# Rewriting the order lists and PSUM banks of a two-layer transformer block on eight cores

### Which function is being tuned?

```python
x = x + layernorm(linear_attention(layernorm(x)))     # 16 heads of 8, causal, elu+1 features, rope
y = layernorm(x)
for l in range(2):                                    # DEPTH
    h = shift_token(y)
    q, k, v = split(h @ wqkv[l], 3)                   # 8 heads of 64
    q, k = rotary_xpos(l2norm(q) * qs[l], l2norm(k) * ks[l])
    y = y + local_attention(q, k, v) @ wo[l]          # windows of 64: own and the one before
    h = layernorm(shift_token(y)) * lg[l] + lb[l]
    a, g = split(h @ w1[l] + b1[l], 2)
    y = y + (a * gelu(g)) @ w2[l] + b2[l]
x = x + layernorm(y)
```

### What does the change do?

All five lists are written anew: each step is there once, as before, with the same instructions and loads. The order within the lists and the banks of TensorE's steps differ. Parts of the diff with the end of TensorE's and ScalarE's lists and the start of GpSimd's:

```diff
 "tensor":
...
-        pt:031@20 o:031@23 h2t:100@0 ot:031@1 qkt:101@36 wo:031@2 s:101@01 ot:130@7 sh:011@6 w1:100@65 w1:110@70
-        wo:130@4 h2t:011@2 sh:110@1 w1:031@23 pt:101@41 w1:041@63 w1:051@42 qkt:111@15 w1:120@47 s:111@56 o:101@23
-        w2:011@1 h2t:110@3 h:111@5 pt:111@47 ot:101@0 qkv:121@213 qkv:131@063 w2:100@1 o:111@45 w1:130@21 wo:101@4
-        qkt:121@32 ot:111@7 s:121@56 w1:140@43 wo:111@7 w1:150@20 qkt:131@72 w2:110@3 sh:101@4 s:131@01 pt:121@26
-        o:121@45 pt:131@60 ot:121@3 o:131@12 h2t:101@7 wo:121@0 ot:131@1 w1:101@53 wo:131@0 sh:111@6 w1:111@10
-        w1:121@54 h2t:111@7 w2:101@4 w1:131@26 w1:141@07 w1:151@45 w2:111@0
+        ot:031@6 qkt:101@13 wo:031@7 h2t:100@6 s:101@45 ot:130@2 wo:120@1 sh:011@0 wo:130@1 pt:101@16 h2t:011@4
+        sh:110@3 o:101@67 w1:031@51 w1:041@23 w1:051@40 w1:100@53 w2:011@4 w1:110@06 h:111@1 qkt:111@24 w1:120@53
+        qkv:121@021 s:111@34 ot:101@1 qkv:131@651 pt:111@24 h2t:110@7 wo:101@0 o:111@23 qkt:121@04 ot:111@3 w1:130@10
+        w1:140@75 s:121@23 wo:111@1 w2:100@7 qkt:131@47 sh:101@0 pt:121@16 s:131@23 w1:150@61 o:121@67 w2:110@4
+        ot:121@1 pt:131@72 o:131@34 wo:121@6 ot:131@7 h2t:101@5 wo:131@4 sh:111@3 w1:101@10 w1:111@71 w1:121@51
+        h2t:111@5 w2:101@4 w1:131@05 w1:141@72 w1:151@07 w2:111@5
 "scalar":
...
-        o:130 guess:111 exps:101 h2t:011 gelu:031 gelu:100 pt:101 gelu:110 gelu:041 gelu:051 qkt:111 gelu:120 exps:111
-        h:111 h2t:110 o:101 sq:121 v:121 guess:121 sq:131 pt:111 v:131 guess:131 gelu:130 qkt:121 o:111 gelu:140
-        gelu:150 qkt:131 exps:121 pt:121 exps:131 pt:131 o:121 h2t:101 o:131 gelu:101 gelu:111 gelu:121 h2t:111
-        gelu:131 gelu:141 gelu:151
+        o:130 exps:101 pt:101 h2t:011 gelu:031 gelu:041 gelu:051 gelu:100 gelu:110 h:111 qkt:111 gelu:120 sq:121 v:121
+        guess:121 o:101 exps:111 sq:131 pt:111 h2t:110 guess:131 v:131 qkt:121 o:111 gelu:130 gelu:140 exps:121
+        qkt:131 pt:121 gelu:150 exps:131 pt:131 o:121 o:131 h2t:101 gelu:101 gelu:111 gelu:121 h2t:111 gelu:131
+        gelu:141 gelu:151
 "gpsimd":
-        r_in:000 r_in:010 slots:000 r_in:001 ar:000 ar:010 future:000 aq:000 ar:020 slots:010 aq:010 r_in:011
-        masks:000 tables:000 ar:030 aq:020 lower:000 r_attn:000 slots:020 add_mid:000 aq:030 ar:001 slots:030
-        r_mid:000 ar:011 slots:001 aq:001 r_attn:010 ar:021 add_mid:010 norms:000 normalize:000 slots:011 r_mid:010
+        r_in:000 r_in:010 r_in:001 ar:000 slots:000 ar:010 slots:010 aq:000 ar:020 future:000 r_in:011 aq:010
+        tables:100 slots:020 ar:030 aq:020 lower:000 r_attn:000 ar:001 aq:030 add_mid:000 tables:000 slots:030
+        r_mid:000 slots:001 masks:000 aq:001 ar:011 slots:011 ar:021 r_attn:010 add_mid:010 norms:000 normalize:000
...
```

More of the change, by code:

```diff
@@ L142 @@
-        wo:130@4 h2t:011@2 sh:110@1 w1:031@23 pt:101@41 w1:041@63 w1:051@42 qkt:111@15 w1:120@47 s:111@56 o:101@23
-        w2:011@1 h2t:110@3 h:111@5 pt:111@47 ot:101@0 qkv:121@213 qkv:131@063 w2:100@1 o:111@45 w1:130@21 wo:101@4
-        qkt:121@32 ot:111@7 s:121@56 w1:140@43 wo:111@7 w1:150@20 qkt:131@72 w2:110@3 sh:101@4 s:131@01 pt:121@26
-        o:121@45 pt:131@60 ot:121@3 o:131@12 h2t:101@7 wo:121@0 ot:131@1 w1:101@53 wo:131@0 sh:111@6 w1:111@10
-        w1:121@54 h2t:111@7 w2:101@4 w1:131@26 w1:141@07 w1:151@45 w2:111@0
+        yt:000@5 aqkv:000@0 yt:010@5 aqkv:010@7 aqkv:020@3 cu:000@5 yt:001@4 aqkv:030@1 at:000 cu:010@3 as:000@6420
@@ new lines @@
+        at:010 cu:020@7 ao:000@6 yt:011@1 as:010@5024 at:020 aqkv:001@3 ao:010@5 awo:000@4 cu:030@3 as:020@5217 at:030
+        aqkv:011@6 aqkv:021@5 as:030@3240 ao:020@6 cu:001@7 h:000@1 ao:030@3 at:001 awo:010@0 qkv:000@542 qkv:010@130
+        aqkv:031@7 cu:011@2 as:001@6045 qkt:000@65 h:010@4 s:000@56 at:011 qkv:020@310 ao:001@2 qkt:010@74 as:011@6215
+        s:010@34 pt:000@61 ao:011@7 o:000@56 qkv:030@127 ot:000@6 pt:010@35 wo:000@4 qkt:020@65 o:010@34 s:020@56
+        awo:001@1 ot:010@3 cu:021@4 wo:010@0 qkt:030@27 sh:000@5 at:021 pt:020@13 s:030@67 h2t:000@2 o:020@34 cu:031@5
@@ new lines @@
+        as:021@2410 w1:000@73 pt:030@62 w1:010@41 w1:020@70 at:031 h:001@6 o:030@23 ot:020@1 qkv:001@673 w2:000@2
+        ao:021@4 h:100@5 as:031@4703 qkv:100@614 ot:030@5 wo:020@2 qkv:011@345 wo:030@1 ao:031@0 qkv:110@267
+        qkt:100@15 qkt:001@07 s:100@56 awo:011@4 sh:010@7 s:001@01 pt:100@56 qkt:011@37 o:100@56 h2t:010@7 ot:100@0
+        s:011@12 w1:030@63 qkt:110@70 w1:040@65 pt:001@74 w1:050@05 s:110@67 w2:010@5 h:011@0 h:110@1 o:001@23
+        wo:100@5 qkv:120@017 pt:110@45 qkv:021@375 ot:001@6 o:110@12 pt:011@64 wo:001@0 o:011@12 qkv:130@563 ot:110@4
@@ new lines @@
+        ot:011@1 qkt:120@04 wo:011@1 qkv:031@472 s:120@56 qkt:021@27 sh:001@0 s:021@34 qkt:130@75 wo:110@2 pt:120@57
+        h2t:001@3 s:130@01 pt:021@26 w1:001@34 sh:100@7 w1:011@67 w1:021@52 qkt:031@36 o:120@45 w2:001@2 s:031@34
+        h:101@2 o:021@01 qkv:101@257 pt:031@63 ot:021@0 pt:130@46 ot:120@3 wo:021@0 o:031@45 o:130@67 qkv:111@250
+        ot:031@6 qkt:101@13 wo:031@7 h2t:100@6 s:101@45 ot:130@2 wo:120@1 sh:011@0 wo:130@1 pt:101@16 h2t:011@4
+        sh:110@3 o:101@67 w1:031@51 w1:041@23 w1:051@40 w1:100@53 w2:011@4 w1:110@06 h:111@1 qkt:111@24 w1:120@53
@@ L149 @@
         ln_in:000 norm_in:000 ln_in:010 norm_in:010 ln_in:001 arope:000 norm_in:001 phi:000 arope:010 den:000
[L150 to L167, removed]
+        arope:020 phi:010 ln_in:011 qslot:000 den:010 phi:020 norm_in:011 mask:000 arope:030 qslot:010 den:020
@@ new lines @@
+        mask:010 arope:001 phi:030 qslot:020 ln_attn:000 den:030 norm_attn:000 mask:020 qslot:030 arope:011 ln_mid:000
+        phi:001 mask:030 norm_mid:000 den:001 arope:021 h:000 ln_attn:010 qslot:001 norm_attn:010 ss:000 phi:011
+        rope:000 ln_mid:010 ss:010 mask:001 den:011 norm_mid:010 rope:010 h:010 max:000 qslot:011 arope:031 rope:020
+        ss:020 mask:011 max:010 o:000 ss:030 phi:021 wo:000 rope:030 o:010 max:020 ln_attn:001 den:021 wo:010
+        norm_attn:001 sh:000 ln_ffn:000 qslot:021 norm_ffn:000 phi:031 max:030 h2t:000 o:020 ln_mid:001 den:031
@@ new lines @@
+        mask:021 norm_mid:001 gate:000 gate:010 h:001 o:030 gate:020 qslot:031 ss:001 w2:000 rope:001 h:100 mask:031
+        ss:100 wo:020 rope:100 ss:011 wo:030 rope:011 rope:110 ss:110 max:100 sh:010 ln_attn:011 ln_ffn:010 max:001
+        norm_ffn:010 norm_attn:011 o:100 h2t:010 max:011 ln_mid:011 gate:030 gate:040 norm_mid:011 gate:050 w2:010
+        max:110 h:011 h:110 wo:100 o:001 ss:120 rope:120 ss:021 o:110 rope:021 o:011 wo:001 ss:130 rope:130 wo:011
+        rope:031 max:120 sh:001 ss:031 ln_ffn:001 max:021 norm_ffn:001 wo:110 h2t:001 max:130 sh:100 gate:001 gate:011
@@ new lines @@
+        ln_ffn:100 gate:021 o:120 w2:001 max:031 h:101 norm_ffn:100 o:021 ss:101 rope:101 o:031 wo:021 o:130 rope:111
+        wo:031 ss:111 max:101 wo:120 sh:011 ln_ffn:011 wo:130 norm_ffn:011 h2t:100 h2t:011 sh:110 o:101 gate:031
+        gate:041 gate:051 w2:011 gate:100 ln_ffn:110 gate:110 h:111 gate:120 norm_ffn:110 ss:121 max:111 rope:121
+        ss:131 wo:101 o:111 h2t:110 rope:131 max:121 wo:111 gate:130 w2:100 gate:140 ln_out:000 sh:101 ln_ffn:101
+        max:131 gate:150 norm_out:000 o:121 w2:110 ln_out:010 o:131 wo:121 norm_ffn:101 wo:131 h2t:101 sh:111
@@ L168 @@
+        ln_ffn:111 gate:101 gate:111 norm_ffn:111 gate:121 norm_out:010 h2t:111 w2:101 ln_out:001 gate:131 gate:141
+        gate:151 norm_out:001 w2:111 ln_out:011 norm_out:011
     """,
     "scalar": """
-        yt:000 av:000 yt:010 av:010 phi:000 av:020 phi:010 aq:000 phi:020 yt:001 av:030 mask:000 aq:010 halve:000
-        ao:000 aq:020 mask:010 phi:030 av:001 ao:010 mask:020 yt:011 halve:100 aq:030 av:011 ao:020 av:021 phi:001
-        mask:030 phi:011 h:000 ao:030 sq:000 v:000 guess:000 sq:010 v:010 aq:001 mask:001 qkt:000 av:031 guess:010
@@ L173 @@
[L173 to L177, removed]
@@ L178 @@
-        guess:120 o:001 v:120 sq:021 pt:110 v:021 guess:021 sq:130 v:130 qkt:120 guess:130 sq:031 v:031 o:011
-        guess:031 qkt:021 o:110 exps:120 qkt:130 exps:021 pt:120 h2t:001 exps:130 gelu:001 gelu:011 pt:021 gelu:021
-        pt:130 qkt:031 o:120 h:101 o:021 sq:101 exps:031 guess:101 v:101 sq:111 pt:031 h2t:100 o:031 qkt:101 v:111
-        o:130 guess:111 exps:101 h2t:011 gelu:031 gelu:100 pt:101 gelu:110 gelu:041 gelu:051 qkt:111 gelu:120 exps:111
-        h:111 h2t:110 o:101 sq:121 v:121 guess:121 sq:131 pt:111 v:131 guess:131 gelu:130 qkt:121 o:111 gelu:140
@@ L183 @@
-        gelu:150 qkt:131 exps:121 pt:121 exps:131 pt:131 o:121 h2t:101 o:131 gelu:101 gelu:111 gelu:121 h2t:111
-        gelu:131 gelu:141 gelu:151
+        yt:000 av:000 yt:010 phi:000 av:010 av:020 yt:001 phi:010 aq:000 av:030 phi:020 mask:000 aq:010 halve:000
+        mask:010 yt:011 av:001 phi:030 ao:000 ao:010 aq:020 phi:001 aq:030 av:011 mask:020 mask:030 av:021 h:000
+        ao:020 ao:030 aq:001 phi:011 sq:000 v:000 phi:021 guess:000 sq:010 v:010 halve:100 mask:001 guess:010 qkt:000
```

(33 more changed lines are left out.)

### Where does the old version spend its time?

How to read it: one execution, slowest core, us unless ns; L and a number is a source line. 1 busy time by engine, 2 the same in 40 slices (tenths; PEclk the granted TensorE clock), 3 DMA queues, 4 the chain that set the end, 5 groups by cost and what they waited for, 6 DMA issues and landing times.

```text
span 260.3 us, 6894 instructions; the slowest of 8 cores (257.5 to 260.3 us)
## 1 busy us (share of the span) xinstructions
PE 220.0 (85%) x2422; PEld 156.3 (60%) x2422; DVE 188.1 (72%) x480; ACT 177.8 (68%) x424; POOL 146.5 (56%) x245
## 2 busy tenths in 40 slices
PE   0868879697989998999799899899988998898770
PEld 0335545363666786566676667687765775677560
DVE  1589578899495869899864999646865568575652
ACT  1339766368376698666998977895957975677530
POOL 6449655765937637686690599371355605843322
PEclk9999999959799999999999999999999999999996
DMA  6686000100011100020013121000100010200001
GB/s 162 185 242 226 0 0 3 41 4 0 3 41 45 23 0 3 3 63 4 0 27 79 23 61 43 4 4 0 24 22 22 0 23 3 64 3 20 23 0 40
DMA packets 5553, 9.95 MB, mean 38 GB/s; under 512 B 912, under 2 KB 2192, under 8 KB 5520
## 3 DMA queue, kind: packets, MB, share of 16 engines
q1 hardware_dynamic: 5088, 8.89, 12.9%
q10 hardware_dynamic: 432, 0.62, 0.8%
HBM read 5.26 MB, written 0.52 MB: 22 GB/s over the span
## 4 chain that ended last, share of the span: by engine, by line
PE 42%; ACT 17%; DVE 16%; POOL 14%; issue 8%; DMA 1%; POOLq 0%; DVEq 0%; ACTq 0%
ACT probs L926 6%; PE psum L676 5%; PE psum L688 4%; POOL qk_rows L1382 4%; PE psum L753 4%; PE psum L625 4%; POOL qk_rows L1386 3%; PE psum L734 3%; PE psum L802 3%; PE psum L789 3%; PE psum L705 3%; PE psum L717 2%; PE psum L642 2%; DVE s_low L1179 2%; PE psum L621 2%
## 5 line engine op out<-in xcount | busy, mean ns | idle before, releaser
L1382 POOL TENSOR_TENSOR qk_rows<-qk_rows,qk_tmp 128x512 f32<-128x512 f32 x32 | 40.7, 1272 | 0.4 <-DVE qk_tmp L1168 0.4
L926 ACT ACTIVATE probs<-psum,s_low 128x128 f32<-128x128 f32 x128 | 34.8, 390 | 4.4 <-DVE s_low L1179 4.4
L676 PE MATMUL psum<-wqkv_sb,h_cols 128*128 128x512 f16 x144 | 34.0, 380 | 1.3 <-DVE o_rows L1192 0.7
L1386 POOL TENSOR_TENSOR qk_rows<-qk_rows,qk_rnorm 128x512 f32<-128x512 f32 x32 | 33.6, 1050 | 2.5
L1367 POOL TENSOR_TENSOR qk_step<-qk_guess 128x16 f32<-128x16 f32 x16 | 3.5, 217 | 41.8 <-ACT qk_guess L891 41.8
L1165 DVE TENSOR_TENSOR qk_rows<-psum,rope 128x512 f32<-128x512 f32 x32 | 21.9, 685 | 2.9 <-POOL qk_rows L1386 1.4
L676 PEld LDWEIGHTS psum<-wqkv_sb,h_cols 128*128 128x128 f16 x144 | 13.1, 98 | 16.9 <-DVE o_rows L1192 1.5
L881 ACT ACTIVATE qk_sq<-psum 128x512 f32<-128x512 f32 x32 | 18.3, 598 | 6.1 <-PE psum L676 6.1
L1179 DVE TENSOR_REDUCE s_low<-psum 128x8 f32<-128x1024 f32 x16 | 19.5, 1221 | 4.1 <-PE psum L705 3.6
L688 PE MATMUL psum<-const,qk_rows 128*128 128x128 f32 x128 | 18.7, 286 | 4.4 <-ACT probs L926 2.7
L823 ACT ACTIVATE probs_t<-psum 128x512 f32<-128x512 f32 x32 | 17.9, 605 | 6.2 <-PE psum L717 6.1
(11 more groups left out here) (171 smaller groups left out, 537.9 us busy)
## 6 DMA issues: line engine op xcount, KB each, us to landing
v_even<-v_rows SPq DMA_DIRECT2D x28, 130.0 KB, 2.3
qk_rows<-in_wqkv SPq DMA_DIRECT2D x1, 768.0 KB, 5.0
k_cols<-in_wqkv SPq DMA_DIRECT2D x1, 768.0 KB, 10.2
x_in<-in_x SPq DMA_DIRECT2D x4, 128.0 KB, 5.0
probs<-in_constants SPq DMA_DIRECT2D x1, 512.0 KB, 9.4
wo_sb<-in_wo SPq DMA_DIRECT2D x1, 512.0 KB, 9.2
out<-x_in SPq DMA_DIRECT2D x4, 128.0 KB, 1.7
w_sb<-in_w SPq DMA_DIRECT2D x1, 384.0 KB, 11.3
```

The costliest lines, as they stand in the source:

```text
L676: mm = pe.matmul(to[:, :], h_cols[st.l][:, x_half, st.j * P:(st.j + 1) * P], wqkv_sb[:, st.l, w_half, w * INNER:(w + 1) * INNER], start=(n ...
L926: act.activation(probs[st.l][:, n, :], bank[b[half]][:, c * P:(c + 1) * P], ACT.Exp, bias=s_low[st.l][:, a, n:n + 1]).then_inc(act_p.of(st ...
L1382: pool.tensor_tensor(rows(w), rows(w), qk_tmp[l][:, w, :], ALU.add).then_inc(pool_qk.of(st), 1)
L1386: pool.tensor_tensor(heads64(rows(w)), heads64(rows(w)), qk_rnorm[l][:, a, w * HEADS:(w + 1) * HEADS].unsqueeze(2).to_broadcast([P, HEADS, ...
```

### How long did it take before?

| | |
|---|---|
| time, median of 3 (lowest to highest) | 262.04 us (261.56 to 263.71) |
| profiled execution: its time, span of the slowest core | 262.24 us, 260.3 us |
| span of the eight cores | 257.5 to 260.3 us |
| mean granted TensorE clock of the slowest core | 0.971 |
| busy: PE, DVE, ACT, POOL | 220.0, 188.1, 177.8, 146.5 us |
| chain that ended last: PE, ACT, DVE, POOL, issue | 42%, 17%, 16%, 14%, 8% |
| TensorE's longest single wait | 6.8 us, at the start, for the first normalized rows |

### What was predicted before the run?

The prediction took a chain alternating between engines to end the kernel, with TensorE fullest. It summed 2.8 us gained, about 1.6 lost to table loads and 0.5 to the early move, some 0.7 us gain: 261.3 us, range 256.5 to 266.0.

### Did it help?

| | before | after |
|---|---|---|
| time, median of 4 (lowest to highest) | 262.76 us (261.56 to 263.71) | 250.73 us (249.85 to 251.87) |
| profiled execution: time, span of the slowest core | 262.24, 260.3 us | 250.65, 248.6 us |
| busy: PE, DVE, ACT, POOL | 220.0, 188.1, 177.8, 146.5 us | 216.1, 187.0, 179.6, 146.9 us |
| chain: PE, ACT, DVE, POOL, issue | 42, 17, 16, 14, 8% | 47, 12, 16, 14, 7% |

Some executions of any of these kernels are slower as a whole (up to 285.2 us), and the times and ratios from here on leave them out. The other engines are about as busy as before, and ScalarE has two table loads more. TensorE stands idle for 32.5 us in place of 40.3, and its matmuls fill 3.9 us less.

A forecast was written before the change was run, and what follows sets the result against it.

The forecast's parts named there:

- What bounds it: Whole kernel: TensorE fullest, but a chain alternating between engines ends it; 9.0 us of the last 20.3 us is dependence.
- What fills the end: Behind the opening of the last chain: work moved there falls where TensorE idles more, 9.0 us in the last 20.3.
- The opening of the last chain: At h:111: qkt:111, w1:120 and s:111 go behind it in TensorE's list, so it opens up to 2.8 us earlier.
- Two more table loads on ScalarE: Between exps:121 and exps:131: gelu:150 adds two table changes of 1.28 us; about 1.6 us lost, perhaps 1 us hidden.
- The rope tables made later on GpSimd: At the start: tables:000, 2.4 us, moves to just ahead of r_mid:000; 0.5 us lost in the sum.
- The rest, not priced: Reordering in the middle: can add or take a few us that the rows don't price.
- The strongest other side: Opening used in full, middle saves another 2 us, loads hidden: about 257 us; chance of over 1% faster 0.34.

### Why was the prediction wrong: it summed the moves it could name?

The main cause, shown by runs: waits closed in all three parts of the kernel, and the gain of each part reaches the end. The spans (median of cores) fell by 11.3 us, from 258.9 to 247.5: 5.8 us in the first 115 us, up to the projection of queries, keys and values of layer 1, tile 1, sequence 0; 2.4 us in the next 80 us; 3.1 us in the last 64. Of these some 8.3 us are idle time of TensorE, closed in all three parts. The other 3.0 us are shorter busy time of the same matmuls, all in the first part. There the clock is one reason, and how much of it the order makes is open: with the old order this part took 115.0 us in one kernel and 113.4 in another.

With only the first part's order new and three banks refitted, the span was 5.7 us shorter than before's and the time 258.0 us (ratio 0.986). With only the middle part old the time was 255.3 us and the span 3.4 us longer than the new kernel's, with only the last part old 255.6 us and 3.7, each far from the 262 us of before. Together that is 12.8 us of span, a little more than the 11.3, since the mixed kernels pay something where old and new meet. The last part alone new gave no gain (262.7 us), but that kernel lost time where the orders meet, with a halved clock on five cores, so it doesn't tell.

- **What bounds it: right.** The prediction said that TensorE is the fullest engine and that waits, not work, set the time. Its idle time went from 40.3 to 32.5 us on the slowest core. That its matmuls would also fill 3.9 us less was not foreseen.
- **What fills the end: half right.** It expected the moved work to fall where TensorE idles more. Behind the turn of the residual that opens the last chain (h:111) 3.6 us more work stood, and 2.0 us of it fell into idle time. The last 20.3 us kept 8.4 of their 9.0 idle us.
- **The opening of the last chain: right in mechanism, near in size by luck.** It gave 2.8 us for three TensorE steps that now stand behind the turn that opens it. Four steps do, and 1.1 us of idle time ahead of them closed too, so the turn came 4.6 us earlier against a step 11 us ahead of it (10.6 us for 15.3). But not all of the moved work was absorbed: the stretch behind gave 1.6 back (50.1 for 48.5), and 3.1 us were left. With the old lists put back for this part alone, and one pair of GpSimd steps in its old order, both lengths were 15.3 and 48.5 again.
- **Two more table loads on ScalarE: wrong.** It charged 1.6 us, as the loads of 1.28 us each stand between the exponentials of the last two tiles. With them taken away, by leaving out one chunk's GELU, the kernel took 251.06 us, no less than 250.73, and its last stretch was 0.2 us shorter. Their room was filled by waits for a TensorE chunk, for the maxima, and for TensorE's own place in its list. An edit that saved the same loads by grouping the steps by table took 256.5 us, some 6 us more; in its trace the exponentials wait for a late matmul.
- **The rope tables made later on GpSimd: not borne out, not tested.** It charged 0.5 us. Layer 0's tables are made in 2.35 us at 33.27 us, and the step behind them, which opens the two layers, begins at 36.07 us, in the old kernel at 36.29. No run took this move alone, so how much earlier that step could have begun is open.
- **The rest, not priced: the step that failed.** It said that the middle "can add or take a few us that these rows don't price" and set it at nothing. The parts ahead of the last 64 us gave 8.2 of the 11.3 us, 5.8 and 2.4, both one way. A rewrite of all lists isn't a handful of moves with noise around it. A sign was in the profile of before: ScalarE idle for 25 us ahead of four groups whose inputs come from TensorE and VectorE, while TensorE waited for ScalarE elsewhere; 8.8 us were left after, and ScalarE's whole idle time fell from 82.5 to 69.0 us. What in the order of the first part closes which wait wasn't taken apart further.
- **The strongest other side** was said to be 257 us, by the full opening, 2 us more of filled middle and hidden loads. All three came about, the middle with four times its size (part of it a faster TensorE), so the direction was foreseen and the range of 256.5 us and up was too narrow on that side.

### What carries over to other kernels?

Price a reordering by stretches: find two points at which both orders have done the same steps, and compare the time between them. In these kernels a stretch kept its own length behind a shift of up to 5.7 us, so what was won early was not lost later, except where two orders met. An order, its PSUM banks and the pairing of engines are one fit: at the joints of two good orders, three wrong banks cost 3.9 us and one exchanged GpSimd pair 2.4 us. And count a table load only after asking what its engine would wait for in its place.

### What did the runs show of the hardware?

- A gap on TensorE can cost more than itself. Behind a wait of TensorE (2.23 us on the core shown) the granted clock was 0.50 (1.2 of 2.4 GHz) for 3.4 us on all eight cores, and the same clock stood behind a wait of 1.5 us on five cores of eight and behind one of 1.8 us on four. Neither the old nor the new kernel has a clock below full between 68 us and the last 20 us.
- Near the start TensorE can be slower than its granted clock says: two 128x384 instructions took 1.49 us on a core of the old kernel at 14.10 us and 0.81 us on one of the new at 13.64 us, both with a clock of 1.00.
- VectorE's normalization of one 128x128 tile took up to 1.28 us beside a 1.26 us GpSimd instruction, and 0.35 us beside short ones.
- A switch of ScalarE's table took 1.28 us in all and the next instruction began 0.02 us behind it, both ways around one activation of 0.47 us. The Trainium skill, page "ScalarE: Activation LUTs", section "What ACT_TABLE_LOAD costs", gives about 1283 ns for the load, which the trace bears out, and a drain of about 1380 ns with it, which it doesn't show: from 220.79 to 223.87 us two loads and the activation between them fill all but 0.05 us.
